# A two-layer graph network: new buffers, a different split of products between VectorE and TensorE in the node stage, and edge counts shared with ScalarE

**Profiler page.** How to read it: one execution, slowest core, us unless ns; L and a number is a source line. 1 busy time by engine, 2 the same in 40 slices (tenths; PEclk the granted TensorE clock), 3 DMA queues, 4 the chain that set the end, 5 groups by cost and what they waited for, 6 DMA issues and landing times.

```text
span 4870.9 us, 61344 instructions
## 1 busy us (share of the span) xinstructions
PE 3058.2 (63%) x16754; PEld 1954.9 (40%) x16754; DVE 3006.3 (62%) x5022; ACT 1437.5 (30%) x4775; POOL 3351.8 (69%) x3420
## 2 busy tenths in 40 slices
PE   0021000002777777776999999999977777777769
PEld 0021000000222222222777777777754444445445
DVE  9969910003555555554666776667667777777761
ACT  0000000001333333332222222222225555555541
POOL 0777777777777777777777777777527777777760
PEclk9999999999999999998999999999989999999985
DMA  5031000002433333337333434444335555555571
GB/s 208 7 53 33 6 7 7 7 7 52 108 108 107 108 108 108 108 108 104 100 111 107 114 108 110 114 111 111 106 98 157 157 155 156 154 155 157 155 124 42
DMA packets 556279, 481.81 MB, mean 99 GB/s; under 512 B 224326, under 2 KB 475464, under 8 KB 555848
## 3 DMA queue, kind: packets, MB, share of 16 engines
q0 software_dynamic: 153760, 303.39, 24.8%
q1 hardware_dynamic: 376776, 155.04, 11.8%
q10 hardware_dynamic: 25696, 22.85, 1.7%
HBM read 425.26 MB, written 55.72 MB: 99 GB/s over the span
## 4 chain that ended last, share of the span: by engine, by line
PE 30%; POOL 30%; issue 19%; DVE 9%; DMA 8%; ACT 2%; DVEq 1%; SPq 1%; POOLq 0%; ACTq 0%
POOL sorted L429 16%; PE ps L1149 10%; POOL acc L450 10%; POOL room L450 5%; PE ps L1243 5%; PE ps L1206 3%; PE ps L1215 3%; PE ps L1104 2%; DMA room<-h_columns 2%; DMA acc<-t_rows,acc 2%; DVE room L754 2%; DMA room<-h_rows,rw 2%; DVE room L626 2%; PE ps L1170 1%; DVE acc L524 1%
## 5 line engine op out<-in xcount | busy, mean ns | idle before, releaser
L429 POOL DMA_INDIRECT sorted<-srec,spos x1564 | 1620.4, 1036 | 608.3 <-issue 476.1
L1149 PE MATMUL ps<-room 128*128 128x512 f32 x1760 | 832.3, 617 | 1062.1 <-DVE room L626 1061.6
L450 POOL DMA_INDIRECT acc<-t_rows,acc x880 | 844.0, 959 | 412.3 <-issue 256.0
L450 POOL DMA_INDIRECT room<-h_rows,rw x880 | 834.5, 948 | 273.7 <-issue 261.0
L1149 PEld LDWEIGHTS ps<-room 128*128 128x128 f32 x1760 | 324.1, 194 | 1569.6 <-DVE room L626 1198.2
L931 ACT ACTIVATE room<-room,rw 128x160 f32<-128x160 f32 x880 | 304.7, 416 | 716.5 <-DMA room<-h_rows,rw 716.5
L1347 PE MATMUL ps<-ws,acc 128*128 128x448 f32 x880 | 432.7, 618 | 114.9 <-ACT acc L1070 114.9
L656 DVE TENSOR_TENSOR room<-room,ps 128x768 f32<-128x768 f32 x220 | 210.0, 954 | 461.2 <-DMA room<-h_rows,rw 461.2
L847 DVE TENSOR_TENSOR acc<-acc,ps 128x768 f32<-128x768 f32 x220 | 209.8, 954 | 251.9 <-issue 179.1
L616 DVE MEMSET acc<- 128x25088 f32 x1 | 21.0, 20965 | 526.7 <-issue 526.7
L727 DVE TENSOR_TENSOR room<-room,ps 128x512 f32<-128x512 f32 x392 | 258.6, 683 | 139.1 <-DMA room<-h_columns 83.8
(11 more groups left out here) (161 smaller groups left out, 5251.5 us busy)
## 6 DMA issues: line engine op xcount, KB each, us to landing
room<-h_columns SPq DMA_DIRECT2D x784, 128.0 KB
sorted<-srec,spos POOLq DMA_INDIRECT x1564
sorted<-acc ACTq DMA_DIRECT2D x1, 14080.0 KB, 50.9
room<-h_rows,rw POOLq DMA_INDIRECT x880, 2.7
acc<-sorted SPq DMA_DIRECT2D x44, 320.0 KB, 3.5
acc<-t_rows,acc POOLq DMA_INDIRECT x880, 3.0
srec<-in_rec POOLq DMA_DIRECT2D x46, 272.0 KB
t_rows<-base SPq DMA_DIRECT2D x49, 176.0 KB
```

The costliest lines, as they stand in the source:

```text
L429: nc.gpsimd.indirect_dma_start(out=eD[l], out_offset=bass.IndirectOffsetOnAxis(ap=spos[:, h, k:k + 1], axis=0), in_=srec[:, h, k * r:(k + ...
L450: nc.gpsimd.indirect_dma_start(out=dst, out_offset=None, in_=table, in_offset=bass.IndirectOffsetOnAxis(ap=idx, axis=0)).then_inc(done, 16)
L1149: last = t.matmul(ps[:, 2 * (s % 2) + w, :], oh[:, s % 2, 2 * w + cc, :], xu[:, t5, 2 * w + cc, 3 * V:XU], start=(cc == 0), stop=(cc == 1))
```

**Timings so far.**

- median of 3 runs: 4868.9 us (4863.58 to 4871.39)
- profiled execution, its own time: 4872.57 us
- its span in the profile: 4870.9 us
- TensorE clock granted, mean: 0.958
- busy: PE / DVE / ACT / POOL: 63% / 62% / 30% / 69%
- stretch 2120 to 3550 us: PE / DVE / ACT / POOL busy: 1323.78 / 951.52 / 393.53 / 992.24 us of 1430
- stretch 480 to 1230 us: PE / DVE / ACT / POOL busy: 37.53 / 190.86 / 19.23 / 571.84 us of 750
- chain that ended last, by engine: PE 30%, POOL 30%, issue 19%, DVE 9%, DMA 8%

**Task.**

```python
h = jnp.maximum(_layernorm(x), 0.0)
# layer 0: message over edges, summed by row = src, then a node update
m0, m1 = _tp(xj0, xj1, e0, e1, wm000, wm011, wm101, wm110)      # xj = h[dst], e = edge attributes
agg = segment_sum(merge(m0 + lin0, m1 + lin1), row)
a0, a1 = split(agg); x0, x1 = split(h)                          # 64 scalars, 32 x 3
u0 = (einsum('eu,ev,uvw->ew', x0, y0, w000)                     # 64 x 64 products, "scalar"
      + 3**-.5 * einsum('euk,evk,uvw->ew', x1, y1, w110)) / sqrt(fan0)   # 32 x 32, "third term"
u1 = (einsum('eu,evk,uvw->ewk', x0, y1, w011)
      + einsum('euk,ev,uvw->ewk', x1, y0, w101)) / sqrt(fan1)   # with y = agg
x = x + h + merge(u0 + lin(x0), u1 + lin(x1))
h = jnp.maximum(_layernorm(x), 0.0)
# layer 1: gather h[src], gate by sigmoid of edge scalars, sum by dst, linear
x = x + linear(h + segment_sum(message * sigmoid(edge_scalars @ W.T + b), dst))
```

**Modification.** In the node stage the scalar products get three buffers of their own (`zz`), and one of two `mb` buffers goes. For the first half of the third term VectorE sums all three components with a reduction into `gs`, and TensorE turns it with one transpose for each 128 columns; before, and still for the second half, VectorE adds two of them and TensorE adds the third while turning. The products of u = 0 and 1 (z1) are issued alternately in one phase, on two halves of the array's rows, and so in two phases a block where there were four. Three small matmuls of the linear part become one wider one in `reduced`. The order in each engine's program changes: VectorE's last `out1` goes ahead of three scalar products, ScalarE's square root and h-copies go earlier, and ScalarE issues two transfers of a block that SyncE issued. In layer 1's scatter, the next piece's loads are issued after five transfers of a piece in place of between pieces, and the transfers wait at four places for the node stage's progress. In the first counting of edges VectorE counts 25 blocks; ScalarE gets the rest by sums of signs against 24 edges between blocks. The scan's output goes to PSUM.

```diff
 EARLY = 10
+STEPS = (0, 4, 9, 13)
...
-CW = C_QUAD + V
+C_EDGE = C_QUAD + V
+SPLIT = 24
+CW = C_EDGE + NB - 1 - SPLIT
...
         keys, blki, blkf, rank, posi = (early(EC) for _ in range(5))
         eq = [early(EC) for _ in range(2)]
-        run = [early(EC) for _ in range(2)]
+        run = [ps[:, 2 * b + 3:2 * b + 5, :].rearrange("p b f -> p (b f)")[:, 0:EC - EARLY * CH] for b in range(2)]
+        below, signs = early(NB - 1 - SPLIT), [early(EC) for _ in range(2)]
         scl = early(WS)
...
         w1x1 = part(V * S // 2)
-        mb = [part(3 * 512) for _ in range(2)]
+        mb = part(3 * 512)
         pz = part(3 * 512)
+        zz = [part(512) for _ in range(3)]
+        gs = part(512)
...
 
-            def rows(b):
-                sp.wait_ge(t_sb, b + 1)
-                sp.dma_start(tD[ds(b * P, P), :], tS).then_inc(u_t_out, 16)
...
-            def one(b, first=False, last=False):
-                if not first:
-                    sp.wait_ge(y_done, b)
-                sp.dma_start(xb, xin[ds(b * P, P), :]).then_inc(u_x_in, 16)
-                for j in range(HSLOTS, 8):
-                    scalars_in(b, j)
-                if not first:
-                    rows(b - 1)
-                if not last:
-                    for j in range(HSLOTS):
-                        scalars_in(b + 1, j)
             sp.wait_ge(hT_out[0], 16 * (HG - HG // 2))
             sp.wait_ge(hT_out[1], 16 * (HG // 2))
-            for j in range(HSLOTS):
-                scalars_in(0, j, True)
-            one(0, True)
-            with loop(sp, 1, NB - 1) as b:
-                one(b)
-            one(NB - 1, last=True)
-            rows(NB - 1)
+            for j in range(8):
+                scalars_in(0, j, j < HSLOTS)
+            with loop(sp, 1, NB) as b:
+                for j in range(8):
+                    scalars_in(b, j)
 
         @block.sync
...
             def scatter(l, load):
                 r = (R0, R1)[l]
 
-                def one(j, h):
+                def one(j, h, ahead=None, behind=None):
                     pool.wait_ge(piece[l][h], (j + 1) * 32)
                     pool.sem_inc(pool_go, 1)
                     for k in range(CH):
+                        if ahead and k == 5:
+                            fetch(*ahead, False)
+                        if behind is not None and k in STEPS:
+                            pool.wait_ge(z0_mm, behind * 8 + 2 * STEPS.index(k))
+                            pool.sem_inc(pool_go, 1)
                         nc.gpsimd.indirect_dma_start(
                             out=eD[l], out_offset=bass.IndirectOffsetOnAxis(ap=spos[:, h, k:k + 1], axis=0),
                             in_=srec[:, h, k * r:(k + 1) * r], in_offset=None).then_inc(sent[l][h], 16)
@@ -433,12 +427,12 @@
                 if load:
 
                     one(0, 0)
-                    with loop(pool, 1, PIECES // 2) as j:
-                        fetch(j, 0, False)
-                        one(j - 1, 1)
-                        fetch(j, 1, False)
-                        one(j, 0)
-                    one(PIECES // 2 - 1, 1)
+                    one(0, 1, (1, 0))
+                    one(1, 0, (1, 1))
+                    with loop(pool, 2, PIECES // 2) as j:
+                        one(j - 1, 1, (j, 0), j * 2 - 3)
+                        one(j, 0, (j, 1), j * 2 - 2)
+                    one(PIECES // 2 - 1, 1, None, PIECES - 3)
                     for h in range(2):
                         pool.wait_ge(sent[l][h], 16 * CH * (PIECES // 2))
...
 
                 c.link(v.tensor_scalar(blki.bitcast(i32), keys.bitcast(i32), 7, None, ALU.arith_shift_right))
-                c.link(v.tensor_copy(blkf, blki.bitcast(i32)))
+                v.tensor_copy(blkf, blki.bitcast(i32)).then_inc(blk_ready, 1)
+                dve.wait_ge(blk_ready, l + 1)
+                last = (SPLIT + 1, NBE)[l]
                 v.memset(junk[:, 2:3], 0.0).then_inc(dv_cnt[l], 1)
-                for b in range(NBE):
+                for b in range(last):
                     dve.wait_ge(dv_cnt[l], b + 1)
                     v.tensor_scalar(eq[0], blkf, iota[:, ds(b, 1)], 0.0, ALU.is_equal, ALU.add,
                                     accum_out=cnt[:, ds(b, 1)]).then_inc(dv_cnt[l], 1)
-                dve.wait_ge(dv_cnt[l], NBE + 1)
-                c.inc(v.memset(junk[:, 0:1], 0.0))
-                dve.wait_ge(dv, c.n)
+                dve.wait_ge(dv_cnt[l], last + 1)
+                if l == 0:
+                    dve.wait_ge(signs_done, NB - 1 - SPLIT)
+                    n = NB - 1 - SPLIT
+                    c.link(v.tensor_scalar(below, below, 0.5, 0.5 * EC, ALU.mult, ALU.add))
+                    c.link(v.tensor_tensor(cnt[:, SPLIT + 1:NB - 1], below[:, 1:n], below[:, 0:n - 1], ALU.subtract))
+                    c.link(v.tensor_scalar(cnt[:, NB - 1:NB], below[:, n - 1:n], -1.0, float(EC), ALU.mult, ALU.add))
+                    c.link(v.memset(cnt[:, NB:NBE], 0.0))
                 v.memset(junk[:, 0:1], 0.0).then_inc(cnt_ready, 1)
 
...
                 def z0_product(j):
 
                     dve.wait_ge(h_rep[j % HSLOTS], 32 * (b * (8 // HSLOTS) + j // HSLOTS + 1))
-                    if j < 3:
-                        dve.wait_ge(g_t, b * 2 + 2)
-                    else:
+                    if j == 0:
+                        dve.wait_ge(g_t, b * 2 + 1)
+                        if not first:
+                            dve.wait_ge(z0_mm, b * 8)
+                    elif j > 2:
                         dve.wait_ge(z0_mm, b * 8 + j - 2)
-                    v.tensor_tensor(pz[:, 512 * (j % 3):512 * (j % 3) + 512].rearrange("p (c n) -> p c n", c=4),
+                    v.tensor_tensor(zz[j % 3].rearrange("p (c n) -> p c n", c=4),
                                     hrep[j % HSLOTS].rearrange("p (c n) -> p c n", c=4),
                                     arep.rearrange("p (o n) -> p o n", o=1).to_broadcast((P, 4, P)),
                                     ALU.mult).then_inc(z0_prod, 1)
@@ -732,9 +736,9 @@
                 def g_product(half):
 
                     if half:
-                        dve.wait_ge(g_t, b * 2 + 1)
+                        dve.wait_ge(g_done, b * 2 + 1)
                     elif not first:
-                        dve.wait_ge(z0_mm, b * 8)
+                        dve.wait_ge(g_t, b * 2)
                     v.tensor_tensor(pz.rearrange("p (k u v) -> p k u v", k=3, v=V),
                                     x1[:, :, 16 * half:16 * half + 16].rearrange("p k (u o) -> p k u o", o=1).to_broadcast((P, 3, 16, V)),
                                     a1.rearrange("p k (o v) -> p k o v", o=1).to_broadcast((P, 3, 16, V)),
@@ -743,15 +747,21 @@
                 def g_sum(half):
 
                     dve.wait_ge(g_made, b * 2 + half + 1)
-                    v.tensor_tensor(pz[:, 0:512], pz[:, 0:512], pz[:, 512:1024], ALU.add).then_inc(g_done, 1)
+                    if half:
+                        v.tensor_tensor(pz[:, 0:512], pz[:, 0:512], pz[:, 512:1024], ALU.add).then_inc(g_done, 1)
+                    else:
+                        if not first:
+                            dve.wait_ge(g_t, b * 2 - 1)
+                        v.tensor_reduce(gs, pz.rearrange("p (k x) -> p x k", k=3), AX.X, ALU.add).then_inc(g_done, 1)
 
 
                 def out1(u):
-                    dve.wait_ge(z1_mm, b * 4 + u + 1)
+                    dve.wait_ge(z1_mm, b * 2 + u // 2 + 1)
                     dve.wait_ge(h_t_sb, b + 1)
-                    if u > 1 or not first:
-                        dve.wait_ge(red_mm, b * 4 + u - 1)
-                    v.tensor_tensor(mb[u % 2].rearrange("p (k c n) -> p k c n", k=3, c=4),
+                    if u or not first:
+                        dve.wait_ge(red_mm, b * 4 + u)
+                    v.tensor_tensor(mb.rearrange("p (k c n) -> p k c n", k=3, c=4),
                                     ps[:, u % 2, :].rearrange("p (o c n) -> p o c n", o=1, c=4).to_broadcast((P, 3, 4, P)),
                                     (aR, xR)[u % 2][p].rearrange("p (k o n) -> p k o n", k=3, o=1).to_broadcast((P, 3, 4, P)),
                                     ALU.mult).then_inc(z1_used, 1)
@@ -783,10 +793,9 @@
                 z0_product(3)
                 behind(normalised, 2)
                 z0_product(4)
-                z0_product(5)
-                z0_product(6)
-                z0_product(7)
                 out1(3)
+                for j in range(5, 8):
+                    z0_product(j)
 
             pairs(dve, node)
...
         def _(act):
             a = nc.scalar
             fill(act, 1)
+            act.wait_ge(in_c, 16)
+            act.wait_ge(blk_ready, 1)
+            for k in range(NB - 1 - SPLIT):
+                at_least(act, signs_done, k - 1)
+                a.activation(signs[k % 2], blkf, ACT.Sign, bias=cst[:, C_EDGE + k:C_EDGE + k + 1], scale=-1.0,
+                             accum_out=below[:, k:k + 1]).then_inc(signs_done, 1)
```

(89 more changed lines are left out.)

**Outcome.** New time over old: 0.952, so faster.

The changed kernel takes 4625.3 us (median of 10 runs, 4609.5 to 4662.8) where the kernel before takes 4868.6 us: a ratio of 0.952, 95% interval 0.949 to 0.955. The profiled execution took 4655.8 us with a span of 4654.1 us, against 4870.9 us.

A forecast was written before the change was run, and what follows sets the result against it. The prediction took the node stage, where VectorE and nearly full TensorE wait for each other, and the counting before the first scatter as what matters: 4869 - 191 - 25 = 4653, so 4655 us, 4590 to 4730.

The forecast's parts named there:

- TensorE is nearly as full as VectorE, and the two wait for each other: Node stage: of 26.3 us a block VectorE works about 18.4 and idles 7.9; TensorE is nearly as full.
- VectorE's waits for the turning (2.2 + 0.7 us a block) and for the square root (2.0 us) go away: Node stage: own buffers remove waits of the second third-term and first scalar product, 2.2 + 0.7 us; earlier square root about 2.0.
- Of the 1.7 us for the repeated scalars most stays: Node stage: most of VectorE's 1.7 us a block for the repeated scalars stays, because SyncE's issues follow the products.
- The reduction costs 1.1 us more: Third term's first half on VectorE: reading 1536 elements where the sum read 512 costs 1.76 for 0.68 us.
- TensorE loses a quarter of the turning, 1.2 us a block, and up to half of z1's 4.7 us: Node stage: TensorE sheds 1.2 us of turning and up to half of z1 if row halves overlap, fitting under 22.4 us.
- The block comes to 22.4 us, and the node stage loses 191 us: Node stage: VectorE's 18.4 + 1.1 + about 2.9 us of waits make 22.4; 3.9 us less over 49 blocks.
- The strongest way to the other side: Node stage: reduction at twice its price and single factor buffer waits, 5 to 6 us a block, give 4,900 us; slower 0.05.
- The scatter beside the node stage ends before it does: Scatter beside the node stage: its own gaps shrink and its new waits should not make it last; no size given.
- The counting gives 25 us: First counting: 25 of 50 passes, each 1.03 us, leave VectorE while ScalarE does 24; about 25 us come off the end.

**Why the prediction was right.**

The main cause is the node stage: a block fell from 26.30 to 23.45 us, 142.6 us over the stage, because TensorE's work in a block got lighter (25.4 to 21.5 us busy) and VectorE stopped waiting for shared buffers (8.0 to 4.0 us idle). The scalar products' own buffers alone brought nothing, and the rest of the change without them 0.2 us a block. Another 39.3 us came off the first scatter and 25.8 us off the counting ahead of it, of 216.8 us between the two profiles. The forecast was 4655 us (4590 to 4730); 4625.3 us was measured. The mechanism was right. That the total came so close is in part luck, since two terms were off by 49 and 39 us in opposite directions.

- *TensorE is nearly as full as VectorE, and the two wait for each other.* Right. With own buffers for the scalar products alone, added to the kernel before, the block took 26.26 us and the kernel 0.998 of its time (0.995 to 1.001): TensorE was still busy 58.4 to 58.6 of 60 us. With all of the change but these buffers the block took 26.10 us, only 0.2 us under the kernel before. That 0.2 is not the worth of lighter TensorE work by itself: the new order makes VectorE wait longer for a shared buffer, and TensorE's clock was low for 282 us of 1174 in that run, for 106 of 1184 before. Undone in the changed kernel, z1 on two row halves is worth 1.0 us a block (46.6 us) and the reduced third term 1.15 us (54.6 us). The new order of the engines' programs and the two transfers that ScalarE now issues were not undone by themselves, so their share is open.

- *VectorE's waits for the turning (2.2 + 0.7 us a block) and for the square root (2.0 us) go away.* Right: the product's wait fell from 43.6 us in 19 blocks to 0.0, the reciprocal's from 38.3 to 0.0, the scalar products' for the turning from 13.9 to 0. The product's wait is the reduction's to take away and not the scalar buffers': it came back with the third term as before (41.4 us in 20 blocks) and stayed with the scalar buffers alone (34.9 us in 19). *Of the 1.7 us for the repeated scalars most stays.* Wrong: 1.3 us are left in 500 us. Which part of the new order took it away was not tried.

- *The reduction costs 1.1 us more.* About right: 1.91 for 0.68 us, 1.2 us more.

- *TensorE loses a quarter of the turning, 1.2 us a block, and up to half of z1's 4.7 us.* The first was too low, the second right. The turning by matmul fell from 4.9 to 2.0 us and four transposes added 0.7, some 2.2 us in all: of 16 matmuls eight go and four transposes come, and a matmul shows as two records in the trace where a transpose shows as one. z1's matmuls with 64 rows fell from 4.7 to 2.3 us a block. The Trainium skill, "TensorEngine Tiling (Array Packing)", section Theoretical Speedup, gives up to 2x where the contracted dimension is at most 64. The trace agrees for z1.

- *The block comes to 22.4 us, and the node stage loses 191 us.* The term that was mis-sized: 23.45 us and 142.6 us. VectorE's own work came out as summed, 19.3 us a block for 19.5, but it waits 4.0 us for the 2.9 priced, and for other things: 2.0 us for the block's halves where 0.8 was left in the sum, 1.4 us in the products by the factors, mostly for the single factor buffer, where nothing was, 0.5 us for scalar matmuls, and almost nothing for the repeated scalars. About 1.2 us of these waits come with TensorE's clock, which the sum left out. TensorE now stands idle for 1.4 to 1.8 us at each block's start until ScalarE has copied the next sums (33.2 us of such waits in 500 us, 1.6 ahead of the same group before), and 20 of 45 such waits are followed by a fall of the granted clock, so that 35 of 45 blocks have some of it. The changed kernel around two such waits (columns: PE, PEld, DVE, ACT, POOL busy; PEclk, the granted clock as a share of 2.4 GHz; DMA):

```profile
2607.00:2609.00 2.00, 0.60 (x10) 0.36 (x7) 1.91 (x2) 1.16 (x4) 1.69 (x4) 1.00 0.70 212
2609.00:2614.00 5.00, 4.97 (x39) 3.48 (x38) 3.53 (x7) 2.69 (x6) 4.09 (x4) 1.00 0.28 80
...
2629.00:2631.00 2.00, 0.45 (x10) 0.21 (x4) 1.83 (x2) 1.02 (x4) 1.39 (x3) 1.00 0.75 201
2631.00:2636.00 5.00, 4.76 (x23) 4.77 (x24) 2.17 (x5) 1.52 (x4) 4.39 (x5) 0.55 0.34 94
```

  Both waits leave TensorE busy for about half a microsecond of two; after the second, the next 5 us run at 0.55 of 2.4 GHz, near the lower of its two levels, 23 matmuls pass in place of 39, and VectorE is busy 2.17 us in place of 3.53. Blocks, cut at the norm's statistics, line up with the clock:

```profile
2683.49:2707.84 24.35, 22.62 (x220) 15.21 (x219) 19.26 (x28) 7.21 (x21) 19.17 (x20) 0.95 0.42 121
2707.84:2730.31 22.47, 20.32 (x212) 14.37 (x208) 19.38 (x28) 7.13 (x20) 17.59 (x17) 1.00 0.41 120
2730.31:2752.39 22.08, 20.32 (x212) 14.37 (x208) 19.36 (x28) 7.03 (x20) 17.50 (x18) 1.00 0.45 131
2752.39:2775.75 23.36, 21.21 (x202) 15.95 (x199) 19.49 (x28) 6.91 (x19) 18.49 (x19) 0.91 0.45 125
```

  That the clock sets these blocks was shown by filling the wait with twelve idle transposes a block: the clock stayed at 1.00, the block took 22.29 us, and 50.6 us came off although TensorE had more to do. 22.4 us was thus the price of a block at full clock.

  The low clock is not new, though. Over 45 blocks it was granted for 106 us before and 116 us after, and blocks wholly at full clock took 25.3 us before (14 of 45) and 22.3 us after (10 of 45): 3.0 us less, close to the 2.85 of the means. The forecast started from 26.3 us, in which that loss lies, and had no term for what of it would stay. What changed is what goes ahead of a fall. After, every fall followed a wait of 1.4 us or more. Before, no fall did, and 20 of 30 came with no idle time of TensorE over 0.3 us just ahead; what made the clock fall there is open.

- *The strongest way to the other side: the reduction costs twice its price, and the single factor buffer makes VectorE wait 5 to 6 us a block.* Neither came: 1.91 us for the 1.76 priced, and 1.4 us of waits in the products by the factors.

- *The scatter beside the node stage ends before it does.* Right: its last issue ended 77 us before the first gather of layer 1.

- *The counting gives 25 us.* Right: the first transfer of the first scatter came 25.8 us earlier, and the scatter ran on from there.

- *Not in the forecast:* the first scatter itself became 39.3 us shorter. The ranking's scan now writes PSUM, so that VectorE's masked copy reads its data from there; before, it read only SBUF. GpSimd's 782 issues of that scatter took 797.1 us before and 758.2 after; those that meet a masked copy took 1.16 us on average before and 0.98 after, the others 0.97 in both. With the scan's output put back to SBUF alone, the issues took 800.2 us and the stretch 1044.0 us for 1001.8. The Trainium skill, "SBUF — State Buffer", section "SBUF: two separate sides", says that VectorE and GpSimd share one pair of ports under an exclusive lock, which a VectorE instruction with two SBUF inputs takes against a GpSimd instruction that reads SBUF. These issues agree in direction.

The two errors, 49 us too much in the node stage and 39 us too little in the first scatter, nearly cancelled. That is why the total was close: the two profiles differ by 216.8 us for the 216 forecast. Of these 216.8, 11.4 lie in layer 1, where the code of the kernel before itself took 1251 us in one profile and 1201 in another.

**What to carry to other kernels.**

Where two engines take turns and both are nearly full, undoing a part from the new kernel and adding it alone to the old one give different answers (for the scalar products' own buffers 129 us and nothing here); run both before a part is called the cause. Compare the granted clock of a stage before and after, and the blocks at full clock with each other: here such blocks were about 1 us shorter than the mean both before and after, and in the changed kernel twelve idle transposes in TensorE's one long wait of a block won that back (50.6 us). A VectorE operand in PSUM in place of SBUF can speed up GpSimd's issues beside it (39 to 42 us of 1041 in the first scatter, which the first gather follows).

**What the runs showed of the hardware.**

The output stage at the end ran at either clock from one profile to the next. In the changed kernel's profile and in that of the kernel before with own scalar buffers added, the last stretch was (columns as above; PEclk is the third number from the end):

```profile
4550.00:4654.00 104.00, 99.40 (x310) 64.59 (x308) 13.72 (x32) 13.75 (x27) 0.00 (x0) 0.55 0.12 39
```

```profile
4760.00:4825.00 65.00, 59.74 (x313) 40.97 (x311) 14.56 (x35) 13.78 (x27) 0.00 (x0) 0.98 0.20 63
```

The same 310 or so matmuls take 104 us at 0.55 and 65 us at 0.98. All eight profiles of this study agree: the four whose stretch from the first gather of layer 1 to the end took 1239 to 1251 us (the kernels before and after among them) show 0.55 to 0.58 in the output, the four of 1201 to 1206 us show 0.93 to 0.98. What decides it was not found.
